# Bias splitting moved into the attention program, row groups 1 and 2 chained together, new task order

## The diff under test

The three rounds that split the biases leave `ffn` and become tasks of the attention program ("bias.n" on TensorE, "part.n" on ScalarE); `ffn` then ends in 24 filling matmuls in place of 10, and the filling ahead of the attention (4 matmuls of 512 columns in fp32 and 12 small ones) becomes "bias.0 warmE.12". In both layers the scalar chains of the gate (sy, am, th, gate, id, ab, and the root of norm_y) take groups 1 and 2 as one, on 128 x 4; gate.1 and Mgate.1 go from VectorE to GpSimd in that. The layer norm's chain takes three small steps off the way to its result (one before the norms, two before the variance) and adds two beside it. All four orders are new. The small norm's squares stay by group, as tasks "nsy". The diff, cut to its core:

```diff
-        twos = m.sb("twos", [P, 3 * SPLIT])
-        minus = m.sb("minus", [P, 3 * SPLIT], BF16)
         pd = [m.ps(f"pd{i}", [P, 512]) for i in range(OWN_TILES // 2)]
-        pb, pq = m.ps("pb", [P, 2 * D]), m.ps("pq", [P, 512])
-        pbb = m.ps("pbb", [P, 512])
-        KEEPING, TAIL = 5, 10
+        pq, pbb = m.ps("pq", [P, 512]), m.ps("pbb", [P, 512])
+        KEEPING, TAIL = 5, 24
...
-            def biases(kept):
-
-                width = 2 * SPLIT + 1
-                areas = [(pb[0:width, 0:D], ones[:, 0:width], k["bsum"][:, 0:D], slice(0, D)),
-                         (pb[0:width, D:2 * D], twos[:, 0:width], k["bsum"][:, D:2 * D], slice(D, 2 * D)),
-                         (pq[0:width, D:2 * D], ones[0:1, 0:width], k["bmx"][0:1, :], slice(2 * D, 3 * D))]
-                for bank, lhs, rhs, cols in areas:
-                    last = nc.tensor.matmul(bank, lhs, rhs, start=True, stop=not kept)
-                    if kept:
-                        split = slice(0, (kept - 1) * SPLIT + 1)
-                        last = nc.tensor.matmul(bank, minus[split, 0:width], k["parts"][split, cols], start=False, stop=True)
-                last.then_inc(bias_summed, 1)
...
-                    pe.wait_ge(ones_ready, 3)
+                    pe.wait_ge(ones_ready, 1)
                     nc.tensor.matmul(pbb[:, 0:1], ones[:, :], k["bsq"][:, :], start=True, stop=True).then_inc(bb_ready, 1)
-                    biases(0)
             for j in LATER:
                 level_done(pe, j)
             for n in range(0, OWN_TILES, 2):
@@ -1115,23 +1096,14 @@
                     for tile in (n, n + 1):
                         last = down(j, tile)
                 last.then_inc(down_ready, 1)
-            for kept in (1, 2):
-                pe.wait_ge(part_kept, kept)
-                biases(kept)
-            pe.wait_ge(b_kept, 1)
             for n in range(TAIL):
-                nc.tensor.matmul(pbb[:, :], k["wgt"][:, 0, 0, 0:P], k["wgt"][:, 0, 0, 0:HR], start=True, stop=True)
+                nc.tensor.matmul(pq[:, :], k["wgt"][:, 0, 0, 0:P], k["wgt"][:, 0, 0, 0:HR], start=True, stop=True)
...
-            for n in range(3):
-                row = slice(n * SPLIT, n * SPLIT + 1)
-                act.wait_ge(bias_summed, n + 1)
-                nc.scalar.activation(k["parts"][row, 0:2 * D], pb[row, :], ACT.Copy)
-                nc.scalar.activation(k["parts"][row, 2 * D:3 * D], pq[row, D:2 * D], ACT.Copy).then_inc(part_kept, 1)
...
+        c.add(nc.scalar.activation(v["in2"], v["lg"], ACT.Exp, scale=-1.0))
...
+        nc.vector.tensor_scalar(t["n2"], t["m2"], float(D), EPS * EPS, ALU.mult, ALU.max).then_inc(self.sem("norm_sq"), 1)
         c.do(nc.vector.tensor_scalar(sq, t["m2"], float(D), None, ALU.mult))
-        nc.vector.tensor_scalar(t["n2"], sq, EPS * EPS, None, ALU.max).then_inc(self.sem("norm_sq"), 1)
...
+        c.add(nc.vector.tensor_tensor(t["rv"], t["in2"], self.k["mv"][:, self.cols, 1], ALU.mult))
...
         c.do(nc.vector.scalar_tensor_tensor(t["at"], t["lw"], 0.5, t["d"], ALU.mult, ALU.mult))
-        c.do(nc.vector.tensor_tensor(t["s"], t["at"], t["rn"], ALU.mult))
-        c.do(nc.vector.tensor_tensor(t["m2"], t["s"], t["s"], ALU.mult))
-        c.do(nc.vector.tensor_tensor(t["m2"], t["m2"], k["mv"][:, self.cols, 1], ALU.mult))
-        nc.vector.tensor_scalar(t["vs"], t["m2"], LN_EPS, None, ALU.add).then_inc(self.sem("var_ready"), 1)
+        c.do(nc.vector.tensor_tensor(t["m2"], t["at"], t["at"], ALU.mult))
+        nc.vector.tensor_tensor(t["vs"], t["m2"], t["rv"], ALU.mult).then_inc(self.sem("var_ready"), 1)
+        c.add(nc.vector.tensor_tensor(t["s"], t["at"], t["rn"], ALU.mult))
+        assert c.n == 3
...
 ORDER = {
     "pool": (
-        "zeros.0 zeros.1 zeros.2 su.0 su.1 qk0.0 su.2 zeros.3 qk0.1 a.0 su.3 sy.0 am.0 qk0.2 gate.0 ab.0 a.1 "
-        "sy.1 qk0.3 am.1 a.2 ab.1 sy.2 am.2 gate.2 ab.2 Msu.0 a.3 sy.3 am.3 gate.3 Msu.1 ab.3 Ma.0 Msu.2 "
-        "Msy.0 Mam.0 Mgate.0 Msu.3 Mab.0 Ma.1 Ma.2 Msy.1 Mam.1 Msy.2 quot.0 Mam.2 Mab.1 xd.0 Mgate.2 Msy.3 "
-        "Mab.2 Mam.3 quot.1 Mgate.3 Mab.3 quot.2 xd.2 quot.3"),
+        "zeros.0 zeros.1 su.0 zeros.2 su.1 su.2 zeros.3 qk0.0 su.3 qk0.1 qk0.2 a.0 sy.0 am.0 gate.0 qk0.3 "
+        "ab.0 a.1 a.2 sy.1 am.1 gate.1 ab.1 Msu.0 a.3 sy.2 am.2 gate.2 Msu.1 ab.2 Ma.0 Msy.0 Mam.0 Msu.2 "
+        "Mgate.0 Msu.3 Mab.0 Ma.1 Ma.2 Msy.1 Mam.1 quot.0 Mgate.1 xd.0 Mab.1 Msy.2 quot.1 Mam.2 quot.2 "
+        "Mgate.2 Mab.2 xd.2 quot.3"),
     "pe": (
-        "turn.0 turn.1 qkv1.0 qkv0.0 turn.2 qkv1.1 qkv0.1 qkv1.2 turn_qk.0 qkv0.2 sc0.0 turn.3 sc1.0 pv0.0 "
-        "turn_qk.1 pv1.0 qkv1.3 out.0 sc0.1 qkv0.3 pv0.1 sc1.1 pv1.1 turn_qk.2 out.1 sc0.2 joined.0 sc1.2 "
-        "pv0.2 pv1.2 turn_qk.3 joined.1 out.2 joined.2 joined.3 joined.4 sc0.3 joined.5 sc1.3 pv0.3 pv1.3 "
-        "joined.6 joined.7 out.3 Mturn.0 warmA.5 wide0.0 wide1.0 warmE.2 Mturn.1 wide0.1 wide1.1 Mturn.2 "
-        "wide0.2 wide1.2 warmE.6 Mturn.3 warmA.5 wide0.3 wide1.3 turn_xd.0 warmA.6 mixed.0 turn_xd.1 warmA.3 "
-        "mixed.1 warmA.1 turn_xd.2 mixed.2 turn_xd.3 mixed.3"),
+        "bias.0 warmE.12 turn.0 qkv0.0 turn.1 qkv1.0 turn.2 qkv0.1 qkv1.1 qkv0.2 turn.3 turn_qk.0 qkv1.2 "
+        "bias.1 sc0.0 bias.2 sc1.0 pv0.0 pv1.0 turn_qk.1 qkv0.3 sc0.1 out.0 sc1.1 pv0.1 turn_qk.2 qkv1.3 "
+        "pv1.1 sc0.2 out.1 warmA.2 sc1.2 pv0.2 pv1.2 turn_qk.3 out.2 joined.0 sc0.3 joined.1 joined.2 pv0.3 "
+        "sc1.3 joined.3 joined.4 pv1.3 joined.5 joined.6 out.3 joined.7 Mturn.0 wide1.0 wide0.0 Mturn.1 "
+        "wide1.1 wide0.1 Mturn.2 wide0.2 wide1.2 Mturn.3 wide0.3 wide1.3 turn_xd.0 warmE.3 mixed.0 turn_xd.1 "
+        "mixed.1 turn_xd.2 warmE.1 mixed.2 warmA.1 turn_xd.3 mixed.3"),
     "act": (
-        "ut.0 norm_u.0 ut.1 norm_u.1 ysq1.0 ysq0.0 norm_u.2 rn.0 ut.2 ysq1.1 ysq0.1 norm_u.3 keys0.0 rn.1 "
-        "ex0.0 ut.3 ex1.0 rd0.0 ysq0.2 rd1.0 ysq1.2 keys0.1 rn.2 norm_y.0 sq_a.0 ex0.1 th.0 rd0.1 ex1.1 "
-        "ysq0.3 ysq1.3 rd1.1 id.0 keys0.2 ba.0 rn.3 ex0.2 norm_y.1 ex1.2 ln2.0 rd0.2 sq_a.1 rd1.2 th.1 "
-        "keys0.3 id.1 norm_y.2 ba.1 sq_a.2 ln4.0 ex0.3 th.2 ln2.1 ex1.3 ln6.0 rd0.3 ln4.1 id.2 rd1.3 ba.2 "
-        "Mnorm_u.0 ln6.1 Mus.0 w12.0 norm_y.3 sq_a.3 Mut.0 ln2.2 th.3 ln4.2 Mnorm_u.1 id.3 ln6.2 Mus.1 ba.3 "
-        "Mut.1 rq.0 Mnorm_u.2 Mnorm_y.0 Mus.2 ln2.3 Msq_a.0 Mut.2 ln4.3 ln6.3 Mth.0 Mnorm_u.3 rq.1 Mid.0 rq.2 "
-        "Mus.3 Mba.0 Mnorm_y.1 Mut.3 Msq_a.1 Mth.1 Mnorm_y.2 Mid.1 Msq_a.2 rq.3 Mth.2 Mnorm_y.3 Mba.1 Msq_a.3 "
-        "Mid.2 xdt.0 Mth.3 Mba.2 Mid.3 xdt.1 Mba.3 xdt.2 xdt.3"),
+        "xln2.0 xln4.0 xln6.0 part.0 ut.0 norm_u.0 ut.1 norm_u.1 ut.2 ysq0.0 ysq1.0 norm_u.2 rn.0 norm_u.3 "
+        "ysq0.1 keys0.0 ysq1.1 ysq0.2 rn.1 part.1 ut.3 ysq1.2 ex0.0 part.2 ex1.0 rd0.0 rn.2 keys0.1 rd1.0 "
+        "ex0.1 ysq0.3 ex1.1 nsy.0 sq_a.0 norm_y.0 rd0.1 keys0.2 rd1.1 ysq1.3 th.0 ex0.2 rn.3 nsy.1 ex1.2 "
+        "rd0.2 id.0 rd1.2 keys0.3 ba.0 sq_a.1 nsy.2 norm_y.1 sq_a.2 ex0.3 th.1 ln2.0 rd0.3 id.1 ln4.0 ba.1 "
+        "ex1.3 ln6.0 rd1.3 ba.2 ln2.1 Mnorm_u.0 Mus.0 nsy.3 ln4.1 w12.0 Mut.0 norm_y.2 sq_a.3 ln6.1 ln2.2 "
+        "th.2 Mnorm_u.1 ln4.2 id.2 rq.0 Mus.1 ba.3 Mut.1 ln6.2 Mnsy.0 Msq_a.0 Mnorm_y.0 Mnorm_u.2 ln2.3 Mus.2 "
+        "ln4.3 Mth.0 ln6.3 Mut.2 Mnorm_u.3 rq.1 Mid.0 Mus.3 Mba.0 rq.2 Mut.3 Mnsy.1 Mnsy.2 Msq_a.1 Mnorm_y.1 "
+        "Msq_a.2 Mth.1 rq.3 Mid.1 Mnsy.3 Mba.1 Mba.2 xdt.0 Mnorm_y.2 Msq_a.3 Mth.2 xdt.1 Mid.2 Mba.3 xdt.2 "
+        "xdt.3"),
     "dve": (
-        "xln1.0 mod1.0 xln3.0 xln5.0 mod1.1 xln7.0 mod2.0 mod2.1 mod1.2 mod1.3 y1.0 mod2.2 y0.0 mod2.3 hs0.0 "
-        "hs1.0 y1.1 fac.0 y0.1 qk1.0 hs0.1 hs1.1 keys1.0 vbd.0 y0.2 fac.1 y1.2 qk1.1 vbd.1 keys1.1 o0.0 o1.0 "
-        "hs0.2 hs1.2 yo.0 fac.2 qk1.2 xa.0 y1.3 vbd.2 y0.3 o0.1 hs0.3 o1.1 keys1.2 hs1.3 yo.1 x1.0 stats.0 "
-        "fac.3 ln1.0 xa.1 qk1.3 ln3.0 o0.2 o1.2 vbd.3 gate.1 yo.2 keys1.3 xa.2 x1.1 stats.1 ln1.1 Mmod1.0 "
-        "ln5.0 ln3.1 ln7.0 o0.3 Mmod2.0 o1.3 ln5.1 x1.2 yo.3 Mmod1.1 stats.2 ln7.1 ln1.2 xa.3 Mmod2.1 ln3.2 "
-        "ln5.2 Mmod1.2 ln7.2 quads.0 Mmod2.2 x1.3 y2.0 stats.3 ln1.3 Mmod1.3 ln3.3 ln5.3 Mxa.0 ln7.3 Mmod2.3 "
-        "quads.1 quads.2 y2.1 y2.2 x2.0 Mxa.1 bmax.0 Mxa.2 Mgate.1 quads.3 y2.3 Ma.3 Mxa.3 x2.1 bmax.1 xd.1 "
-        "x2.2 bmax.2 res.0 x2.3 bmax.3 res.1 xd.3 res.2 res.3"),
+        "xln1.0 xln3.0 xln5.0 mod1.0 xln7.0 mod2.0 mod1.1 mod1.2 mod2.1 mod1.3 mod2.2 y0.0 y1.0 mod2.3 hs0.0 "
+        "hs1.0 y0.1 fac.0 y1.1 qk1.0 hs0.1 y0.2 keys1.0 hs1.1 y1.2 vbd.0 fac.1 qk1.1 hs0.2 hs1.2 o0.0 fac.2 "
+        "keys1.1 vbd.1 o1.0 qk1.2 y0.3 vbd.2 yo.0 hs0.3 keys1.2 y1.3 xa.0 o0.1 o1.1 hs1.3 yo.1 fac.3 qk1.3 "
+        "vbd.3 o0.2 o1.2 keys1.3 xa.1 yo.2 x1.0 xa.2 stats.0 ln1.0 Mmod1.0 ln3.0 ln5.0 x1.1 stats.1 ln7.0 "
+        "ln1.1 Mmod2.0 o0.3 o1.3 Mmod1.1 ln3.1 yo.3 x1.2 stats.2 ln5.1 ln1.2 xa.3 ln7.1 Mmod2.1 ln3.2 quads.0 "
```

(174 more changed lines are left out.)

48 lines of the change are left out of this document (23 added, 25 removed).

## The program it belongs to

```python
x = x + L0_ffn(L0_cond(cond, x))        # scan over 64 steps, then a quantized MLP
x = x + L1_ffn(L1_cond(x, cond))        # below

def plin(x, w, b): return expmap0(logmap0(x) @ w + b)
...
    xn = layer_norm(logmap0(x))
    xm = expmap0(xn * (1 + sc_msa) + sh_msa)
    q = _to_heads(plin(xm, w_q, b_q))
    k = _to_heads(plin(xm, w_k, b_k))
    v = _to_heads(plin(xm, w_v, b_v))
    qt, kt, vt = (logmap0(q), logmap0(k), logmap0(v))
    scores = jnp.einsum('bhqd,bhkd->bhqk', qt, kt) / math.sqrt(HD)
    attn = jax.nn.softmax(scores, axis=-1)
    out_h = expmap0(jnp.einsum('bhqk,bhkd->bhqd', attn, vt))
    attn_out = plin(_from_heads(out_h), w_o, b_o)
    attn_t = g_msa * logmap0(attn_out)
    x = mobius_add(residual, expmap0(attn_t))
    residual = x
    xn = layer_norm(logmap0(x))
    xm = expmap0(xn * (1 + sc_mlp) + sh_mlp)
    ff = plin(plin(xm, w_f1, b_f1), w_f2, b_f2)
    ff_t = g_mlp * logmap0(ff)
    return mobius_add(residual, expmap0(ff_t))
# L1_ffn: x and weight rounded to an fp6 grid in blocks of 32, then x @ weight.T + bias
```

## Baseline

| | before |
| --- | --- |
| median of 3 runs | 412.04 us (411.51 to 413.19) |
| profiled execution, own time | 410.88 us |
| its span, slowest core | 409.1 us |
| its cores | 403.8 to 409.1 us, granted clock 0.971 to 0.988 |
| busy, share of the span | PE 91%, VectorE 76%, ScalarE 64%, GpSimd 56% |
| down product of layer 0 | about 255 to 274 us of the span |
| attention and MLP of layer 1 | about 274 to 409 us |

### One profiled run, no edit

How to read it: one execution, slowest core, us unless ns; L and a number is a source line. 1 busy time by engine, 2 the same in 40 slices (tenths; PEclk the granted TensorE clock), 3 DMA queues, 4 the chain that set the end, 5 groups by cost and what they waited for, 6 DMA issues and landing times. The chain is left out here.

```text
span 409.1 us, 8687 instructions; the slowest of 8 cores (403.8 to 409.1 us)
## 1 busy us (share of the span) xinstructions
PE 373.0 (91%) x2697; PEld 263.1 (64%) x2697; DVE 309.1 (76%) x869; ACT 261.5 (64%) x765; POOL 229.1 (56%) x465
## 2 busy tenths in 40 slices
PE   7999999999999999899999998989999778878674
PEld 6989899999999997333333343636566554435363
DVE  3456656767668676599999998756798899998873
ACT  1444444444555555999999992524568988887851
POOL 3545466777777563699999982213212434345581
PEclk9999999999999999999999999969889999989989
DMA  7989322325441000880000000007900440000002
GB/s 172 273 280 306 104 79 80 84 79 107 104 95 65 2 1 2 130 181 0 0 2 1 2 0 0 2 0 142 163 6 2 105 104 3 0 0 2 1 26 77
DMA packets 23348, 28.45 MB, mean 70 GB/s; under 512 B 1603, under 2 KB 18950, under 8 KB 23302
## 3 DMA queue, kind: packets, MB, share of 16 engines
q1 hardware_dynamic: 23296, 27.90, 27.8%
q10 hardware_dynamic: 6, 0.00, 0.0%
HBM read 26.75 MB, written 1.15 MB: 68 GB/s over the span
## 5 line engine op out<-in xcount | busy, mean ns | idle before, releaser
L372 PE MATMUL s_gsum<-k_hs,k_w0t 128*128 128x128 f32 x512 | 78.0, 288 | 0.0
L358 PE MATMUL s_gsum<-k_hs,k_w0t 128*128 128x128 f32 x504 | 71.0, 284 | 0.2
L372 PEld LDWEIGHTS s_gsum<-k_hs,k_w0t 128*128 128x128 f32 x512 | 67.2, 192 | 1.5
L951 ACT ACTIVATE k_rows<-a_pg,k_wxscale 128x512 f32<-128x512 f32 x88 | 66.1, 864 | 0.0
L358 PEld LDWEIGHTS s_gsum<-k_hs,k_w0t 128*128 128x128 f32 x504 | 61.0, 191 | 4.4 <-ACT k_hs L502 3.0
L569 POOL TENSOR_SCALAR s_hleak<-k_hs,k_leak 128x128 f32<-128x128 f32 x126 | 49.4, 392 | 20.9 <-ACT k_hs L502 18.9
L502 ACT ACTIVATE k_hs<-s_gsum 128x128 f32<-128x128 f32 x128 | 35.5, 277 | 35.5 <-DVE s_gsum L714 34.8
L902 PE MATMUL a_pg<-a_xq,k_wgt 128*128 128x512 bf16 x160 | 47.8, 380 | 2.9 <-DVE k_rows L991 1.6
L873 POOL TENSOR_TENSOR k_rows<-a_up,k_rows 128x512 f32<-128x512 f32 x39 | 48.9, 1278 | 2.3 <-ACT a_up L956 2.3
L513 DVE TENSOR_TENSOR s_gsum<-s_gsum,k_hs 128x128 f32<-128x128 f32 x64 | 19.2, 299 | 39.5 <-ACT s_gsum L497 34.9
L997 DVE TENSOR_REDUCE a_part<-k_rows 128x1 f32<-128x512 f32 x77 | 48.7, 676 | 0.0
(11 more groups left out here) (383 smaller groups left out, 752.6 us busy)
## 6 DMA issues: line engine op xcount, KB each, us to landing
k_hs<-in_x_turned_dram SPq DMA_DIRECT2D x15, 512.0 KB, 5.3
k_rows<-g_rows SPq DMA_DIRECT2D x12, 512.0 KB, 13.9
s_wada<-in_L_cond_w_ada_dram SPq DMA_DIRECT2D x1, 1536.0 KB, 7.9
k_rows<-in_L_cond_w_f_dram SPq DMA_DIRECT2D x1, 1024.0 KB, 10.6
k_rows<-n_L_cond_w_f_turned_dram SPq DMA_DIRECT2D x1, 1024.0 KB, 15.6
k_xm<-in_x_own_dram SPq DMA_DIRECT2D x1, 1024.0 KB, 8.9
t_qbd<-in_L_cond_w_f_dram SPq DMA_DIRECT2D x2, 512.0 KB, 5.3
t_qbd<-n_L_cond_w_f_turned_dram SPq DMA_DIRECT2D x2, 512.0 KB, 6.7
```

Of the source, the lines that this page charges most:

```text
L358: last = nc.tensor.matmul(gsum[t % 2][c][:, 0:P], k["w0t"][:, kc, c * P:(c + 1) * P], state_in(t, kc), start=False, stop=(kc == C - 1))
L372: nc.tensor.matmul(gsum[t % 2][c][:, 0:P], k["w0t"][:, C + kc, c * P:(c + 1) * P], x_step(t, kc), start=False, stop=False)
L951: nc.scalar.activation(silu[:, n % SILU, :], pg[n % NB][:, :], ACT.Silu, scale=k["wxscale"][:, j:j + 1]).then_inc(silu_ready, 1)
```

## A guess before measuring

It took TensorE as full where the bias rounds land, and VectorE and ScalarE as the bound from 345 us. -3.8 - 0.6 - 0.6 + 3 - 2.5 = -4.5 us, from 412.04 to 407.5 us, between 403.5 and 411.5.

## On the chip

Change in run time: +0.33%.

The changed kernel took 412.98 us (median of 18 runs, 411.23 to 414.42 where no core ran at a much lower clock) against 411.44 us before: ratio 1.0033, interval 1.002 to 1.0045. It is a third of a per cent slower, where 407.5 us was forecast. The profiled execution took 413.0 us; its slowest core spans 411.2 us, all cores 405.2 to 411.2 us.

A forecast was written before the change was run, and what follows sets the result against it.

The forecast's parts named there:

- The earlier start: Border before the attention: 24 filling matmuls follow the down product without a gap, so attention starts 3.8 us earlier.
- Shorter layer norm and no filling ahead of the first transpose: Attention's opening: three layer norm steps less save 0.6 us; first transpose no longer behind filling, some 0.6 us more.
- The two bias rounds: bias.1 and bias.2 land where TensorE is busy 19.27 of 20 us; about 2.7 us each, charged 3 us together.
- waits for keys: TensorE waits in the attention, claimed to take in part of the bias rounds, hence 3 us charged for two.
- Joined chains and new orders: From 345 us: VectorE loses 4.4 us of gates, ScalarE some 3 us; 2.5 us counted, as group 1 waits.
- the stretch from which the prediction took its bound: From 345 us on, VectorE and ScalarE bound together, 22.11 and 21.56 of 25 us busy.
- That joining would hold group 1 back and let engines idle: Both layers: VectorE, ScalarE idle behind GpSimd, TensorE clocks lower; gives back some 5 us, about 413 us; no own chance.

## Looking back

### Why the prediction was wrong

The main cause of the outcome: the attention starts 4.1 us sooner on the median core, and the attention layer hands it back before its first output. From the first transposed group to the first attention output the median core took 31.4 us before and 37.4 us after in the first two traces, and 30.0 and 35.5 us when both kernels were run again on other chips. Put into the order of before, the start with its two bias rounds made this stretch 34.4 us; with the two rounds left out it was 30.0 us again, and the undisturbed cores ended at 401.4 us in place of 405.6 (before: 405.6 to 406.0). So the two rounds of bias splitting, which before ran in the down product, ahead of the filling that held VectorE at the border, were moved into a stretch where TensorE has hardly a gap (19.27 of 20 us busy before), and cost 4.2 to 4.4 us there. The new order of the attention layer would lengthen the same stretch without them too (36.9 us with the rounds and the start of before), so in the changed kernel the two causes lie over each other and don't add up.

Step by step:

- **The earlier start, forecast -3.8 us.** Right in mechanism and size. VectorE's wait at the border fell from 4.12 to 0.53 us, and the attention began 14.3 us after the down product's first matmul in place of 18.4 us (median of the cores). The filling matmuls ran at 0.22 us each.
- **Shorter layer norm and no filling ahead of the first transpose, forecast -1.2 us.** Half of it came on the median core: from the attention's first VectorE instruction to the end of the first copied transpose it took 7.2 us after and 7.8 us before. The three steps are gone, but the filling is not: the new order keeps 12 small matmuls (24 records in the trace), and three bias products, ahead of the first transpose. On four of the eight cores they ran at the full clock, the small ones in 2.94 us as before, ended ahead of the rows, and the whole took 6.84 us, 1.0 us less than before. On cores 0, 2 and 6 most of them ran at the granted clock of 0.5, 1.2 GHz, and on core 4 some. On core 0 the small ones took 4.90 us and ended at 278.7 us, 2.6 us after the first group's rows were ready at 276.1, and the whole took 9.15 us on these three cores. TensorE had idled 2.15 us at the border on all eight, so the length of that gap doesn't tell the cores apart. The Trainium skill, page TensorE: Matmul & The Clock Gate (What's actually happening), says that the gate has these two levels and goes by how busy TensorE has lately been; the 0.50 and 1.00 in these rows agree with the levels.
- **The two bias rounds, forecast +3 us.** Right in kind, undersized: 4.2 us on the spans, 4.4 us to the first output. On the changed kernel's chain of waits they take 2.0 and 2.4 us, less than the 2.7 us that the prediction priced for one; but it let 2.4 of its 5.4 us vanish in waits for keys, and in the order of before next to nothing of them did.
- **Joined chains and new orders, forecast -2.5 us.** This is the step that failed: it credited the new order with the steps it saves VectorE and ScalarE, and it gained nothing. With the start and the rounds in place in both, orders and chains of before against the new ones, the median core took 405.6 and 405.9 us. Its parts are large and cancel: against the order of before with the rounds, the first stretch is 1.1 us longer (34.4 to 35.5), the one from the first to the fourth output 4.6 us shorter (37.8 to 33.2), and the last 2.9 us longer (55.7 to 58.6). Counting the small steps that leave VectorE and ScalarE was no measure for that; one of the two gates that left VectorE had stood at 338 us, ahead of the stretch from which the prediction took its bound. Splitting the joined chains where they stand cost 6.5 us, so joining does save time inside this order, and the order around it loses as much.
- **That joining would hold group 1 back and let engines idle, the way named to the slower side.** In the MLP part it did queue group 3's chain behind the joined one, but with group 3 put ahead the kernel's last stretch grew by 2.8 us, and with the whole MLP part of before it was 59.0 against 58.6 us. The MLP part's order and chains are not the cause, nor is its thinner filling: with the 28 filling matmuls of before the median core took the same 405.9 us.

With the orders alone, without the new start and rounds, the kernel was 1.4% slower than before (1.0097 to 1.0184): the new order leaves TensorE 4.05 us idle where the second bias round would stand. So the order and the rounds belong together: with the rounds in it the first stretch is 35.5 us, and without them (and with the start of before) 36.9, so there they cost nothing more. How the sum is shared between the two depends on which comes first; together they lengthen the first stretch by 5.5 us.

On one chip the changed kernel's median core took 405.9 us and the one before 406.0. The time is the slowest core's, median 408.9 against 408.1 us there, and this is where the 0.3% shows on that chip. The filling ahead of the first transpose bears on it. The three cores of the changed kernel's first trace on which it ran mostly at 1.2 GHz are its three slowest (411.2, 410.6 and 409.1 us; the others 405.2 to 408.6). In the trace from the other chip it was one core, again the slowest: 410.0 us against 404.2 for its neighbour, of which 3.0 us were there at the down product's first matmul already, 1.6 us came up to the first copied transpose, and 1.2 us in the last stretch. In the two traces of the kernel before no core took over 8.3 us to the first copied transpose. Leaving these matmuls out was not tried, so it is not shown by an experiment that they cost the 0.3%. It also stays open which task of the attention layer's new order makes the last stretch 2.4 us longer than before; putting back the MLP part did not change it.

### What to carry to other kernels

A wait at a barrier is gained in full when the work that caused it goes away, and only by the difference when the work goes to another place: price it there by the stretch's bound, and charge its whole busy time where one engine is 95% busy and its order stays the same. When a change brings a new order of many tasks, don't credit it with the instructions it saves; compare when the first and the last group's results appear. And with eight cores look at each core's granted clock before a time is believed: here a kernel whose undisturbed cores were 4.2 us faster than before was slower in its own time.
